# Four attention layers on eight cores: layer 1's query products moved ahead of its attention, and part of each group's maxima moved behind the value product

## The chip, the cores and the metric

The program runs on the 8 cores of one Trainium2 chip. Each core does one half (256 rows) of one of the four batch items' final output; two cores share an item and both compute layers 0 to 2 for all its 512 rows. No data passes between cores. The metric is the device time of the slowest core, in microseconds.

## The reference

Four blocks follow one another on a tensor `x` of 4 x 512 x 512, each with cross attention to `ctx` (4 x 512 x 512), all in float32:

```python
# layer 0: 16 heads of 32, layer norm before, MLP with 4 x 512 hidden behind
x = x + attention(layernorm(x) @ Wq, ctx @ Wk, ctx @ Wv) @ Wo;  x = x + gelu(layernorm(x) @ W1) @ W2
# layer 1: 32 query heads of 16 on 8 key heads, additive mask 512 x 512, norm behind
q, k, v = x @ Wq + bq, ctx @ Wk + bk, ctx @ Wv + bv
x = layernorm(softmax(q k^T / 4 + mask) v @ Wo + bo + x)
# layer 2: 16 heads of 32, keys and values from layernorm(ctx), gated
x = x + tanh(gate) * attention(x @ Wq, a @ Wk, a @ Wv) @ Wo
# layer 3: latents x ask the 1024 rows concat(ctx, x), key mask, rms norm, MLP
```

Softmax subtracts the row's maximum, so the maxima of all scores over the keys are needed before the exponentials.

## The kernel before

Everything stays in SBUF. The work of the whole program is one hand-ordered list, `STEPS`, which `layer_steps` builds layer by layer. Each engine's block walks this same list and takes its own part of every step, so the order of the list is the program order of PE, ACT, DVE, POOL and SP (the queue of most small DMAs) alike. They meet through semaphores.

Steps that matter here:

- `("q", n, u)`, `("k", ...)`, `("v", ...)`: a 128-column product of 12 matmuls, high and low halves of the operands (3 matmuls for each of 4 chunks). `("part", step, c)` is chunk c of it, three matmuls. ACT evicts q and k into one of the `parts` buffers (L1332) and makes its high half (L1340), POOL the low one (L932), and SP stacks them by DMA into `qs` or `ks`.
- A `unit` is a set of heads: 4 units in layers 0, 2 and 3, 8 in layer 1 (4 query heads each). For a unit all maxima come first. `emax` (L1113) scores two row tiles into the banks of the scores, and DVE reduces them (L1529 in layer 1, with the mask added; L1533 elsewhere). It is used ahead of the attention. `max` (L1123) scores one tile into one of two ring banks, DVE reduces it (L1547 in layer 1), and it is used inside the attention, for the units further on. `maxT` (L1134) transposes the unit's maxima on PE; DVE writes them negated in two halves (L1562, L1563), and SP sends them by two DMAs (L874 in layer 1, L871 elsewhere) into a row of the query stack. The first `score` of a unit waits for these DMAs (`mrow_in`).
- `score` (L1154): two matmuls, in layer 1 on top of a mask that ACT has copied into the bank (L1264), or, for slots 2 and 5 of a unit, with four more matmuls that add the mask (L1166, L1167). ACT takes the exponential (L1358, 1 us), then copies the mask for the score after next.
- `pv` (L1184): the value product of one group of keys. A group is (unit, kt), and the scores of group g+1 are issued in group g. `heads`: with the last key tile of a unit, ACT and DVE take the values and denominators (L1369, L1578 and on).

In layer 1 before: `xT`, q0, q1, v3 and v1 (v of layer 3, whose input `ctx` is at hand), ten pairs of `emax`, v2, then 32 groups. q2 and q3 stand in the fill of the attention, at places 30 and 65 (`Q1_AT`). `FILL[1]` says how many fill steps (max, maxT, q) each group gets.

Weights come in three slots; `with_splits` places each `load` (an ACT-issued DMA of 1 MB, L737) behind the last use of the slot's former weight, and the four `split` steps behind it. In a split ACT waits for the load and makes the high half of a chunk (L1320); DVE or POOL makes the low half (L741). The place of the first split comes from costs that the planner gives each step (`pe_time`: a product chunk 0.64, emax 0.43, max 0.22, maxT 0.3, score 0.43, pv 0.4) and a load time of 8.0:

```python
here = freed
while here < first and at[here] < at[freed] + LOAD_TIME:
    here += 1
```

Load 16 is layer 2's k weight, in the slot that layer 1's q weight leaves; load 17 is layer 2's v weight, behind v2.

## Time and profile before

| | us |
|---|---|
| median of 3 runs | 774.68 |
| lowest and highest | 772.53, 797.24 |
| the profiled execution, its own time | 780.77 |
| its span on the slowest core (6) | 778.6 |
| spans of the 8 cores | 766.7 to 778.6 |
| PE, DVE, ACT, POOL busy on core 6 | 682.1, 434.4, 376.2, 160.9 |

In the span of core 6, layer 0's attention takes about 69 to 131 us, its MLP 148 to 251, layer 1 251 to 441 (first exponential at 287.6, last value product at 439), layer 2's attention begins at 506, layer 3's at 638. The profile's "idle before" is the time that an engine stood before the instruction, and the arrow names what it was released by. The granted clock is a share of TensorE's full speed, 1.00 for 2.4 GHz and 0.50 for 1.2 GHz.

### The profile page before, as it was taken

How to read it: one execution, taken by the hardware profiler on the slowest of the kernel's cores; microseconds unless marked ns; L12 is line 12 of the kernel's file. 1: busy time of each engine (PE TensorE's matmuls, PEld its weight loads, DVE VectorE, ACT ScalarE, POOL GpSimd, SP SyncE). 2: the span in 40 equal slices, each digit the busy share in tenths (PEclk: the TensorE clock that was granted, in tenths of full speed). 3: DMA queues.
4: the chain of work that ended last, by engine and by line, in shares of the span. 5: the costliest groups of instructions: out<-in, count | busy, mean ns of one | idle time of the engine just before them, and what ended most of it. 6: DMA issues, size and time to landing. Idle time of an engine off the chain costs nothing.

```text
span 778.6 us, 10158 instructions; the slowest of 8 cores (766.7 to 778.6 us)
## 1 busy us (share of the span) xinstructions
PE 682.1 (88%) x3648; PEld 433.6 (56%) x3648; DVE 434.4 (56%) x820; ACT 376.2 (48%) x507; POOL 160.9 (21%) x140
## 2 busy tenths in 40 slices
PE   6778999899999878888788889879998889897798
PEld 4555334778888643333333466634357666554787
DVE  4757662568541376676664364936424833753663
ACT  5503664052431436777977424256625125752541
POOL 2303421112003700010321012736102111310100
PEclk9889999899999969999977999989999999999799
DMA  8396000483333610011100133770006636100440
GB/s 264 69 222 188 31 2 1 121 231 109 108 109 110 174 50 7 2 56 57 53 2 2 33 88 87 164 218 2 2 2 160 153 106 200 27 3 0 172 152 28
DMA packets 38479, 69.35 MB, mean 89 GB/s; under 512 B 3358, under 2 KB 6111, under 8 KB 38432
## 3 DMA queue, kind: packets, MB, share of 16 engines
q1 hardware_dynamic: 23120, 38.83, 19.9%
q10 hardware_dynamic: 15312, 29.89, 11.8%
q8 instruction: 31, 0.51, 0.3%
q14 instruction: 16, 0.13, 0.1%
HBM read 40.75 MB, written 0.52 MB: 53 GB/s over the span
## 4 chain that ended last, share of the span: by engine, by line
PE 59%; DVE 18%; DMA 9%; ACT 6%; issue 5%; POOL 1%; SPq 1%; ACTq 0%; DVEq 0%; POOLq 0%
PE bank L1005 8%; PE bank L1007 7%; PE bank L1006 7%; PE score_banks L1154 6%; PE bank L1123 5%; PE bank L1205 5%; DVE mcol L1533 5%; PE bank L1207 4%; PE bank L1184 3%; ACT pt L1358 3%; PE score_banks L1246 3%; PE score_banks L1248 3%; PE score_banks L1247 3%; DVE bank L1547 2%; DMA w<-in_down 2%
## 5 line engine op out<-in xcount | busy, mean ns | idle before, releaser
L1358 ACT ACTIVATE pt<-score_banks 128x1024 f32<-128x1024 f32 x160 | 159.6, 1019 | 96.0 <-PE score_banks L1154 80.7
L1547 DVE CUSTOM_DVE_ANT_0 bank<-bank,wide 128x512 f32<-128x512 f32 x108 | 73.4, 708 | 32.1 <-PE bank L1123 31.6
L1550 DVE TENSOR_REDUCE mcol<-bank 128x1 f32<-128x512 f32 x96 | 64.6, 686 | 47.5 <-PE bank L1123 46.8
L1320 ACT ACTIVATE w_high<-w 128x512 fp32r<-128x512 f32 (+1 forms) x116 | 67.1, 615 | 37.8 <-DMA w<-in_o 11.3
L1005 PE MATMUL bank<-x_high,w_high 128*128 128x512 f32 (+1 forms) x208 | 77.4, 372 | 3.8 <-ACT denT L1380 1.1
L1006 PE MATMUL bank<-x_high,w_low 128*128 128x512 f32 (+1 forms) x208 | 75.0, 361 | 0.0
L1007 PE MATMUL bank<-x_low,w_high 128*128 128x512 f32 (+1 forms) x208 | 74.8, 360 | 0.0
L741 POOL TENSOR_TENSOR w_low<-w,w_high 128x512 fp32r<-128x512 f32 (+1 forms) x44 | 53.6, 1234 | 80.1 <-ACT w_high L1320 79.8
L1533 DVE TENSOR_REDUCE mcol<-score_banks 128x2 f32<-128x1024 f32 x48 | 56.5, 1223 | 23.9 <-PE score_banks L1113 23.9
L932 POOL TENSOR_TENSOR part_full<-part_full,part_high 128x512 fp32r<-128x512 f32 (+1 forms) x21 | 26.5, 1263 | 175.8 <-ACT part_high L1340 175.8
L741 DVE TENSOR_TENSOR w_low<-w,w_high 128x512 fp32r<-128x512 f32 x72 | 53.1, 766 | 16.3 <-ACT w_high L1320 16.1
L1264 ACT ACTIVATE score_banks<-mask_raw 128x1024 f32<-128x1024 f32 x48 | 49.3, 1028 | 18.7 <-DVE mcol L1529 17.2
L1123 PE MATMUL bank<-ks 64*128 64x512 f32 x108 | 47.1, 493 | 12.3 <-DVE mcol L1547 10.6
L1205 PE MATMUL bank<-pt,v 128*32 128x512 f32 (+1 forms) x512 | 55.4, 504 | 1.4 <-ACT pt L1358 0.7
L1154 PE MATMUL score_banks<-qs,ks 99*128 99x512 f32 (+1 forms) x192 | 51.2, 373 | 5.8 <-ACT pt L1358 4.4
L1578 DVE STREAM_TRANSPOSE denT<-bank 128x512 f32<-128x512 f32 (+1 forms) x20 | 13.3, 663 | 74.9 <-PE bank L1207 50.2
L1207 PE MATMUL bank<-pt,ones 128*32 128x512 f32 (+1 forms) x512 | 53.9, 493 | 0.0
L1005 PEld LDWEIGHTS bank<-x_high,w_high 128*128 128x128 f32 x208 | 41.6, 200 | 14.3 <-issue 2.8
L1123 PEld LDWEIGHTS bank<-ks 64*128 64x128 f32 x108 | 19.4, 198 | 52.6 <-issue 52.2
L1154 PE MATMUL score_banks<-ks 64*128 64x512 f32 x128 | 40.1, 508 | 9.1 <-ACT score_banks L1264 5.0
L1006 PEld LDWEIGHTS bank<-x_high,w_low 128*128 128x128 f32 x208 | 41.7, 201 | 5.1
L1007 PEld LDWEIGHTS bank<-x_low,w_high 128*128 128x128 f32 x208 | 41.5, 199 | 5.4
(171 smaller groups left out, 1252.3 us busy)
## 6 DMA issues: line engine op xcount, KB each, us to landing
w<-in_up ACTq DMA_DIRECT2D x7, 1024.0 KB, 6.2
ks<-part_high SPq DMA_DIRECT2D x24, 256.0 KB, 4.3
w<-in_down ACTq DMA_DIRECT2D x6, 1024.0 KB, 5.3
ks<-pt SPq DMA_DIRECT2D x18, 256.0 KB, 4.0
w<-in_o ACTq DMA_DIRECT2D x4, 1024.0 KB, 8.9
qs<-part_high SPq DMA_DIRECT2D x14, 256.0 KB, 4.3
ks<-part_full SPq DMA_DIRECT2D x12, 256.0 KB, 4.5
w<-in_q ACTq DMA_DIRECT2D x3, 1024.0 KB, 6.9
```

Source lines behind the costliest of these rows:

```text
L741: return engine.tensor_tensor(low, whole, high.bitcast(F32), ALU.subtract)
L1005: nc.tensor.matmul(o, high, m_high, start=(c == 0), stop=False)
L1006: nc.tensor.matmul(o, low, m_high, start=False, stop=False)
L1007: last = nc.tensor.matmul(o, high, m_low, start=False, stop=(c == NC - 1))
L1123: nc.tensor.matmul(o[:, :], q_head(g, j)[rows, t * P:(t + 1) * P], k_of(g, h, kh)[rows, :], start=True, stop=True).then_inc(ring_full[Fals ...
L1154: last = nc.tensor.matmul(o, k_of(g, kt // NT, kh)[rows, kt % NT * P:(kt % NT + 1) * P], q_head(g, j)[rows, 0:L.queries], start=n != 1 or ...
L1205: nc.tensor.matmul(num[rows, 0:L.queries], v_at(n, kt)[:, f0:f0 + 32], p_, start=kt == 0, stop=kt == L.kt - 1)
L1207: last = nc.tensor.matmul(den[rows, 0:L.queries], ones[:, :], p_, start=kt == 0, stop=kt == L.kt - 1)
L1320: nc.scalar.activation(high_of[SLOT[i]][:, c, 0:width(i)], weight_slot(i)[:, c, :], ACT.Copy).then_inc(w_high_done, 1)
L1358: nc.scalar.activation(pt[:, i % PTB], score_banks[:, 2 * (i % 2):2 * (i % 2) + 2, :], ACT.Exp, scale=L.scale).then_inc(exp_done, 1)
L1533: nc.vector.tensor_reduce(mcol[:, g % 2, h, L.qt * j + t:L.qt * j + t + 2], early_bank(e), AX.X, ALU.max).then_inc(emax_done, 1)
L1547: nc.vector.tensor_tensor_reduce(bank[:, :], bank[:, :], wide[:, 0, t, :], 1.0, LOWEST, ALU.add, ALU.max, col).then_inc(free_of(step), 1)
```

## The change

Layer 1's q2 and q3 join v1 and v2 in the products ahead of the attention, woven with now twelve pairs of early maxima, which begin behind the twelfth quarter product. Their results lie in two more `parts` buffers (in `at` and `at_high`) until units 1 and 3 are through, since the query stack has room for two; their stacking on SP stands at `("heads", 1, 1)` and `("heads", 1, 3)`. In each group of layer 1 the fill past the third step now stands behind `pv` and `heads`, as in layers 0 and 2. In all layers the `maxT` that closes an early unit stands one step later (behind the next `emax`, or, for the last early unit, first in the fill). The four additions of the MLP bias on POOL (`biased`) move behind `up1`.

```diff
 WOVEN = ("q0 q1 v0 q2 v1 q3 v2 v3",
-         "q0 q1 v3 v1",
+         "q0 q1 v3 q2 q3 v1 v2",
...
-FIRST = (15, 15, 12, 20)
-EARLY = (16, 10, 16, 16)
-
-Q1_AT = (30, 65)
+FIRST = (15, 12, 12, 20)
+EARLY = (16, 12, 16, 16)
+
 K3_AT = (3, 5)
-FILL = ((3, 3, 4, 3, 4, 4, 2, 3, 4, 4, 0, 0, 0, 0, 0, 0),
-        (6, 5, 4, 5, 4, 5, 4, 5, 4, 4, 4, 5, 4, 5, 4, 5, 4, 4, 4, 5, 4, 4, 4, 5, 4, 4, 2, 0, 0, 0, 0, 0),
-        (3, 4, 3, 3, 4, 4, 3, 3, 2, 4, 1, 0, 0, 0, 0, 0),
-        (0, 0, 0, 2, 3, 2, 2, 1, 2, 0, 2, 1, 3, 3, 2, 2, 2, 1, 2, 2, 3, 1, 0, 0, 0, 0, 0, 0, 0, 0, 0, 0))
+FILL = ((4, 3, 4, 3, 4, 4, 2, 3, 4, 4, 0, 0, 0, 0, 0, 0),
+        (4, 4, 4, 4, 4, 4, 4, 4, 4, 4, 4, 4, 4, 4, 4, 4, 4, 4, 5, 4, 4, 4, 5, 4, 4, 4, 5, 0, 0, 0, 0, 0),
+        (4, 4, 3, 3, 4, 4, 3, 3, 2, 4, 1, 0, 0, 0, 0, 0),
+        (1, 0, 0, 2, 3, 2, 2, 1, 2, 0, 2, 1, 3, 3, 2, 2, 2, 1, 2, 2, 3, 1, 0, 0, 0, 0, 0, 0, 0, 0, 0, 0))
...
     def early(count):
-        return [[("emax", n, *p)] + closes(*p) for p in pairs[:count]]
+        out, closing = [], []
+        for p in pairs[:count]:
+            out.append([("emax", n, *p)] + closing)
+            closing = closes(*p)
+        return out
 
     def late(count):
-        out = []
+        out = closes(*pairs[count - 1])
...
-        first_unit = len([p for p in pairs if p[0] == 0])
-        steps += in_parts(woven, early(done)[:first_unit], FIRST[n])
-        steps += [s for piece in early(done)[first_unit:] for s in piece]
-        steps += [("part", v(2, 3), c) for c in range(NC - 1)] + [v(2, 3)]
+        steps += in_parts(woven, early(done), FIRST[n])
...
-    for place, step in {1: [(Q1_AT[0], q(2)), (Q1_AT[1], q(3))], 3: [(K3_AT[0], k(3)), (K3_AT[1], k(3, 1))]}.get(n, []):
+    for place, step in {3: [(K3_AT[0] + 1, k(3)), (K3_AT[1] + 1, k(3, 1))]}.get(n, []):
...
-        steps += part[0:1] + ahead[0:1] + part[1:2] + ahead[1:2] + (part[2:] if n in (1, 3) else part[2:3])
+        steps += part[0:1] + ahead[0:1] + part[1:2] + ahead[1:2] + (part[2:] if n == 3 else part[2:3])
         steps += ([("pv_half", n, u, kt)] if n != 1 else []) + [("pv", n, u, kt)]
...
-        steps += [] if n in (1, 3) else part[3:]
+        steps += [] if n == 3 else part[3:]
...
-        steps += [("xT", n, "mid", c) for c in range(NC)] + [("biased", n, "down")]
+        steps += [("xT", n, "mid", c) for c in range(NC)]
...
-            if n == 0 and name == "up1":
-                steps.append(("norm", 2, "ctx"))
+            if name == "up1":
+                steps += ([("norm", 2, "ctx")] if n == 0 else []) + [("biased", n, "down")]
...
-PARTS_OF = ((0, 1, 2, 3, 4, 5), (0, 1), (0, 1, 4), (0, 1, 2, 3, 4, 5))
+PARTS_OF = ((0, 1, 2, 3, 4, 5), (0, 1, 0, 6, 7), (0, 1, 4), (0, 1, 2, 3, 4, 5))
...
-             ("q", 0, 2): (("q", 0, 2), ("k", 0, 3, 0))}
+             ("q", 0, 2): (("q", 0, 2), ("k", 0, 3, 0)),
+             ("q", 1, 2): (), ("heads", 1, 1): (("q", 1, 2),), ("q", 1, 3): (), ("heads", 1, 3): (("q", 1, 3),)}
...
+        parts += [(at[:, c, :], at_high[:, c, :].bitcast(F32)) for c in (2, 3)]
...
-        split_stacked = [sem(f"split_stacked{i}") for i in range(2 + PTB)]
+        split_stacked = [sem(f"split_stacked{i}") for i in range(4 + PTB)]
```

## Rows read from the trace of the kernel before

**Rows 1.** The page, part 1: busy us, share of the span, instructions.
```profile
PE 682.1 (88%) x3648; PEld 433.6 (56%) x3648; DVE 434.4 (56%) x820; ACT 376.2 (48%) x507; POOL 160.9 (21%) x140
```

**Rows 2.** Busy time by stretch: us, busy of each engine, PEclk, DMA share, GB/s.
```profile
256.00:287.00 31.00, 24.84 (x91) 16.71 (x89) 16.74 (x47) 8.66 (x13) 13.76 (x12) 0.75 0.31 101
287.00:439.00 152.00, 126.76 (x580) 51.43 (x579) 92.48 (x251) 119.95 (x129) 20.38 (x16) 0.90 0.10 29
274.00:280.00 6.00, 3.18 (x8) 1.27 (x8) 6.00 (x21) 0.00 (x0) 0.24 (x1) 0.50 0.01 1
384.00:404.00 20.00, 17.51 (x71) 6.88 (x70) 12.35 (x34) 16.86 (x21) 8.90 (x7) 0.74 0.01 2
```

**Rows 3.** Timeline, layer 1's early stage: start us, us, engine, line, [idle before <-releaser].
```profile
257.95 0.19 PEld L1005 LDWEIGHTS bank<-x_high,w_high 128*128 128x128 f32 x1
...
269.36 0.81 PE L1113 MATMUL score_banks<-ks 64*128 64x512 f32 x4
...
274.21 0.79 PE L1113 MATMUL score_banks<-ks 64*128 64x512 f32 x2 [0.50 <-DVE mcol L1529]
...
275.51 0.80 PE L1113 MATMUL score_banks<-ks 64*128 64x512 f32 x2 [0.51 <-DVE mcol L1529]
...
284.49 1.97 ACT L1264 ACTIVATE score_banks<-mask_raw 128x1024 f32<-128x1024 f32 x2 [17.22 <-DVE mcol L1529]
...
287.64 1.02 ACT L1358 ACTIVATE pt<-score_banks 128x1024 f32<-128x1024 f32 x1 [1.18 <-PE score_banks L1154]
```

**Rows 4.** Landing of load 17 (L737, 285 to 300 us); chain and timeline, layer 2.
```profile
DMA to landing us min/median/max: 5.2/5.2/5.2
...
504.53 13.03 DMA w<-in_o
...
517.59 0.63 ACT L1320 ACTIVATE w_high<-w 128x512 fp32r<-128x512 f32 x1 [7.33 <-DMA w<-in_o]
```

**Rows 5.** Timeline of ACT, the exponential behind the first value product.
```profile
296.70 1.03 ACT L1358 ACTIVATE pt<-score_banks 128x1024 f32<-128x1024 f32 x1 [3.11 <-PE score_banks L1154]
```

**Rows 6.** Timeline of PE, value products of kt 0; the first matmul of q2.
```profile
313.35 1.06 PE L1184 MATMUL bank<-pt,vone 128*32 128x512 f32 x8
...
319.83 0.50 PE L1005 MATMUL bank<-x_high,w_high 128*128 128x512 f32 x1
...
333.76 1.40 PE L1184 MATMUL bank<-pt,vone 128*32 128x512 f32 x8
...
352.13 1.06 PE L1184 MATMUL bank<-pt,vone 128*32 128x512 f32 x8
```

**Rows 7.** Timeline at a unit's last group (unit 2, kt 3).
```profile
346.80 0.46 PE L1123 MATMUL bank<-ks 64*128 64x512 f32 x1 [0.18 <-DVE mcol L1547]
...
349.14 0.72 DVE L1578 STREAM_TRANSPOSE denT<-bank 128x512 f32<-128x512 f32 x1 [1.08 <-ACT at L1369]
...
350.07 1.02 ACT L1358 ACTIVATE pt<-score_banks 128x1024 f32<-128x1024 f32 x1 [1.06 <-PE score_banks L1167]
```

**Rows 8.** Timeline, last maximum, maxT and first score (unit 3); same score, unit 7.
```profile
339.73 0.49 PE L1123 MATMUL bank<-ks 64*128 64x512 f32 x1
...
341.11 0.27 PE L1134 MATMUL bank<-ident,mcol 128*16 128x128 f32 x1 [0.67 <-DVE mcol L1547]
...
344.48 0.50 PE L1154 MATMUL score_banks<-ks 64*128 64x512 f32 x2 [0.43 <-DMA ks<-nm_lo]
...
423.36 0.80 PE L1154 MATMUL score_banks<-ks 64*128 64x512 f32 x2 [1.55 <-DMA ks<-nm_lo]
```

**Rows 9.** Timeline at maxT in layer 0 (first unit) and layer 3 (both early units).
```profile
56.94 0.28 PE L1134 MATMUL bank<-ident,mcol 128*16 128x128 f32 x1 [1.32 <-DVE mcol L1533]
...
58.43 4.72 DVE L1533 TENSOR_REDUCE mcol<-score_banks 128x2 f32<-128x1024 f32 x4 [0.58 <-PE score_banks L1113]
...
616.16 1.22 DVE L1533 TENSOR_REDUCE mcol<-score_banks 128x2 f32<-128x1024 f32 x1 [0.90 <-PE score_banks L1113]
...
626.72 0.27 PE L1134 MATMUL bank<-ident,mcol 128*8 128x128 f32 x1 [2.34 <-DVE mcol L1537]
```

## Prediction

> **What bounds the kernel now.** I read first the page's busy shares, then busy time by stage, then the timeline of each stage that the diff touches. The page shows PE busy 88% of the span, DVE 56%, ACT 48% [rows 1]: TensorE's order of work is where a change counts, except where a stage shows otherwise. The stages do. In layer 1's attention (287 to 439 us) ACT is busy 119.95 of 152 us and PE 126.76, neither full [rows 2]: exponentials, mask copies, scores and maxima wait for one another in a ring. In the early stage of layer 1 (256 to 287 us) PE works at a mean clock of 0.75, and between 274 and 280 us at 0.50, the lower level of 1.2 GHz [rows 2]: PE's twelve-matmul products run out and only the early maxima are left, paced by DVE (one pair in 275.51 - 274.21 = 1.30 us) [rows 3]. So an edit is worth what it does to these waits, not to busy time.
>
> **Early stage.** Before, q0, q1, v3 and v1 run from 257.95 to 269.36, 2.85 us each; then come ten early maxima with PE idle between, then v2 at the slow clock; masks are placed from 284.49 and the first exponential runs at 287.64 [rows 3]. After, emaxes start one product earlier (266.5, or some 267.5 when q0's stacked rows have landed). Twelve of them last 12 x 1.30 = 15.6 us on DVE, plus 0.7 for v1's eviction and 0.6 for the transposed maxima: 284.5. PE fills the gaps with q2, q3 and v1 at full clock, v2 ends by 285, two mask copies (1.97 us) follow, and the first exponential starts at about 286.6: 1 us gained, with q2 and q3 already done.
>
> **The loads that follow.** q3 is the last user of the (1,q) weight, so load 16 moves up. Summing the planner's costs from q3 on: five emaxes 2.15, eight quarter products 5.12, maxT 0.30, one score 0.43 give 8.00 at the second score, just where the planner's 8.0 load time ends. So both loads (16 and 17) are issued at the first exponential, and ACT meets the first split of load 16 right behind the second exponential and its mask copy, 2 to 3 us later. A load issued alone here lands in 5.2 us [rows 4]: ACT then stands still for about 3 us, and behind it stand the third exponential, the mask copies, hence scores 4 onward on PE. The upper bound is in layer 2, where the same pattern exists: a load issued at 504.53 took 13.03 us, and ACT idled 7.33 before its split [rows 4]; here that would be 8 to 10 us. I take 3, as here only two loads share the queue. Against it: group 0 had six maxima ahead of its value product and ACT idled 3.11 us behind them [rows 5]; now three stand there. These two cancel. The splits themselves cost the same as where they were. Early stage in all: -1 us (bounds -3 and +7).
>
> **q2 and q3 out of the attention.** The value products of kt 0 of units 1, 2 and 3 start at 313.35, 333.76, 352.13 [rows 6], and q2 begins at 319.83: the unit with it takes 20.41 us, the one without 18.37. Twice 2.04 is -4.1 us. Their six stacking DMAs and two fills stay behind the same pv_done on SP, so no queue gets later; ACT's two evictions each and POOL's subtraction move to the early stage, where ACT and POOL have room [rows 2].
>
> **Maxima behind the value product.** In a group the fourth maximum waits for DVE to free its ring bank (0.18 us of idle at 346.80, and 0.65 from the third to the fourth), so pv starts 0.65 us earlier without it. But the maximum is issued anyway before the next score: net 0.4 us less between two groups' scores. Where ACT has slack this is nothing. It counts where ACT waits for PE, at kt 3: 1.06 us before the exponential at 350.07 [rows 7]. Seven unit ends x 0.4 = -3 us. Bounds: a loss of 3, since the fourth maximum now stands behind `heads` on DVE, whose transpose there begins only at 349.14 [rows 7]; a gain of 8, if 0.3 us comes back in each of 26 groups.
>
> **Transposed maxima that now come late.** This is the edit's price. Fill entries are 17 per unit (16 maxima and maxT) against four per group; the late list starts with nine for unit 1, so maxT of units 1 to 7 falls on entries 8, 25, 42, 59, 76, 93, 110. By the counts that is position 0, 1, 2, 3, 4, 4, 4 of groups 2, 6, 10, 14, 18, 22, 26, and positions 3 and 4 now lie behind pv. The first score of a unit, one group on, needs its DMA. From the last maximum (339.73) to maxT (341.11) pass 1.38 us, from maxT to that score (344.48) 3.37 [rows 8]. Before, maxT stood between the two scores and the wait was small, 1.55 us at the last unit, where it was largest [rows 8]. After, in units 5 to 7: pv 1.06, maximum, 1.38, 3.37, so the score starts 4.75 us behind the last maximum instead of 0.5. ACT would be busy for about 1.1 us of that: 3.1 us each. Unit 4: 2.1. Unit 3: 0.5. Sum 11.9. While PE stands, pv and the second score's bank become ready, and the wait of 1.06 at kt 3 shrinks: five times 0.8 back. I take +8 (bounds +4 and +16). Queued behind the waiting score on PE are the maxima, the second score and pv; ACT waits for the scores, DVE for the maxima.
>
> After PE's long wait at 272 to 280 us the clock was 0.50, and 384 to 404 us, with short ones, shows 0.74 [rows 2]. The Trainium skill, "TensorE: Matmul & The Clock Gate", section "HAM oscillation — how this bites in real kernels", says that a DMA wait between bursts of matmuls can lower the clock, so that the next burst starts slow. By that rule the four late scores would each be followed by matmuls of twice the length, and this term would be at its upper bound; by the row at 423.36 alone, where the wait is shorter, it would not.
>
> **Other layers.** maxT of the first unit now stands behind one more emax, that of the second behind the first score. In layer 0 PE idled 1.32 us before the transpose at 56.94, and DVE idled 0.58 before 58.43 and some 0.4 for the transpose (0.28 long, and two semaphores): -1.0 us [rows 9]; such idles of 1.32 stand before both transposes of layers 0 and 2. I take -1.0 and -0.8 for layer 0, -1.0 for layer 2 (its second is hidden by the 13.03 us load [rows 4]). In layer 3, where a combination stands before it, DVE's idle of 0.90 before 616.16 and some 0.5 for the transpose give -1.4, and PE's 2.34 at 626.72 goes as well [rows 9], as the value products there need nothing from it: -2.2. Sum -6.4 (bounds -3 and -8). The four bias additions behind up1 are read by the last addition of the MLP alone, and POOL is 21% busy [rows 1]; they lie beside the matmuls: 0. If that cover were gone they would cost their own few us.
>
> **The sum:** -1 - 4.1 - 3 + 8 - 6.4 = -6.5 us. The profiled execution took 780.8 us (span 778.6), 6 above the median of 774.7; the sum is a difference and I apply it to the median: 768.2, said as 768.
>
> **Rivals.**
> - The late maxima decide (slower or no gain). Place: the first score of units 4 to 7. At +16, with nothing from the pv order and -3 from the other layers: -1 - 4.1 + 0 + 16 - 3 = +8, so 782.6. It ends above before once this term passes 14.5. For: 3.37 us of latency is fixed by the rows. Against: ACT catches up. Chance 0.15, of it 0.04 above +2%.
> - The new order lifts attention to ACT's rate: -8 there, late maxima only +4, -7 elsewhere: -1 - 4.1 - 8 + 4 - 7 = -16, so 758.6. For: ACT has 32 idle us in the stage [rows 2]. Against: PE's ring takes the same time per group in either order. Chance 0.13.
> - ACT stands at the split of load 16 as long as in layer 2: 8 more, 776. For: row at 517.59 [rows 4]. Against: fewer transfers then. Chance 0.12.
> - The change does nothing that shows, gains in the other layers being hidden by waits for loads: 774. Chance 0.10.
> - Forecast 0.50, itself 763 to 773.
>
> The range leaves out half of the fast rival and of the slow one: 757 to 779. About 2% is what a measurement of this kernel tells from no change, here 15.5 us. Below 759.2 lie most of the fast rival, 0.10; above 790.2 0.04; within 0.86.
>
> **What would show it.** Right: first exponential near 286.6 with PE clock near 1.0 from 266 to 285; ACT idle of 2 to 4 us before a weight split just behind it; PE idle of over 2 us before the first scores of units 5, 6 and 7, released by the DMA of the negated maxima; DVE's early maxima in layers 0 and 3 without a gap at maxT. Wrong: units of 17 us or less; no DMA wait at those scores; low clock all through units 4 to 7; a split wait of 7 us.

## The result, and the profile after

The change makes the kernel slower: 788.33 us median against 777.59 for the kernel before in the same series, ratio 1.0135, 95% interval 1.0093 to 1.0176. The forecast was 768 with a range to 779. In the series of runs below the kernel before had medians of 777.6 to 794.5 us, so only ratios to the runs beside a kernel count, and stage times within a profile; differences in us are given where the kernel before took the same (777.6 to 777.8 in the first three series). Some executions of any kernel are some per cent longer, with a lower granted clock on the cores of one die: they stay out of the means, ratios and differences below, and of one profile (the held engine) only the other die is read.

The page after, part 1, answers to [rows 1]:

```profile
PE 684.4 (87%) x3648; PEld 430.8 (55%) x3648; DVE 431.8 (55%) x820; ACT 377.4 (48%) x507; POOL 160.3 (20%) x140
```

Busy time by stretch on its slowest core, core 1 (us, busy of each engine, PEclk, DMA share, GB/s), answers to [rows 2]:

```profile
256.00:287.00 31.00, 29.75 (x123) 18.43 (x123) 19.71 (x54) 12.39 (x21) 18.32 (x15) 1.00 0.38 111
287.00:439.00 152.00, 114.59 (x506) 44.05 (x506) 89.80 (x246) 107.72 (x114) 18.37 (x15) 0.83 0.10 29
```

Over the span busy times are as before: the work is the same. What changed is when it is done. The early stage is as forecast, PE full and at clock 1.00. In the 152 us from 287 on PE gets 114.59 us of work done where it did 126.76. Differences of instruction starts on ACT's timelines, each a mean over the 8 cores, say where the time lies (U0 to U6: first exponential of a unit of layer 1 to that of the next, U7 to its last):

```
stage (us, mean of 8 cores)                 before   after    forecast
start to layer 0's first exponential         70.75   68.04   -1.8, with the next
layer 0's attention                          57.71   61.00
layer 0's last exp. to x transposed, layer 1 123.55  124.15   0
x transposed to first exponential, layer 1   34.77   34.65   -1
layer 1's attention, U0 to U7               149.56  154.45   +0.9 (-4.1 - 3 + 8)
  of it U0 / U1 / U2 / U3         18.15 21.09 18.63 21.61 / 20.02 19.90 18.62 19.79
  of it U4 / U5 / U6 / U7         19.04 19.21 18.81 13.01 / 21.36 21.25 21.42 12.10
layer 1's last exp. to layer 2's first       68.79   69.87   -1.0
layer 2's attention                          59.05   58.41    0
layer 2's last exp. to layer 3's first       68.15   63.57   -3.6
layer 3's attention and the end             139.45  139.24    0
```

These sum to +1.6, the difference of the mean spans (771.8 and 773.4) of the two profiled executions. That of the kernel before was a long one (780.8 us). Over comparable runs (23 of the kernel before, from the series of the first experiments, and 3 of the changed one) the cores' mean is 768.0 before and 775.3 after, their slowest 775.3 and 785.6: 7.3 and 10.3 us more. Part of what the two profiles hide is layer 0's MLP, found with the last experiments.

The late transposed maxima, as PE's timeline of core 1 after has them (answers to [rows 8]):

```profile
370.24 1.06 PE L1186 MATMUL bank<-pt,vone 128*32 128x512 f32 x8
371.24 0.28 PE L1136 MATMUL bank<-ident,mcol 128*16 128x128 f32 x1
371.45 0.49 PE L1125 MATMUL bank<-ks 64*128 64x512 f32 x1
374.49 1.22 PE L1156 MATMUL score_banks<-ks 64*128 64x512 f32 x3 [2.55 <-DMA ks<-nm_lo]
...
376.07 1.93 PE L1186 MATMUL bank<-pt,vone 128*32 128x512 f32 x8
...
396.15 1.22 PE L1156 MATMUL score_banks<-ks 64*128 64x512 f32 x3 [2.67 <-DMA ks<-nm_lo]
...
417.46 0.73 PE L1156 MATMUL score_banks<-ks 64*128 64x512 f32 x3 [2.56 <-DMA ks<-nm_lo]
...
438.61 1.22 PE L1156 MATMUL score_banks<-ks 64*128 64x512 f32 x4 [3.03 <-DMA ks<-nm_lo]
```

Behind pv stand maxT, one maximum, then the first score of the unit, 3.25 us after maxT, with PE empty for 2.55 us. All as forecast. And the matmuls behind it are slow: pv takes 1.93 us for 1.06. The clock of that place (same columns as above):

```profile
372.00:376.00 4.00, 1.51 (x6) 0.83 (x6) 1.06 (x4) 1.29 (x2) 0.00 (x0) 0.71 0.03 8
376.00:380.00 4.00, 4.00 (x16) 1.52 (x15) 3.02 (x8) 2.29 (x3) 0.00 (x0) 0.50 0.16 20
```

At 0.50, the level of 1.2 GHz, PE is busy all 4 us. The Trainium skill, "TensorE: Matmul & The Clock Gate", section "HAM oscillation — how this bites in real kernels", says that a DMA wait between bursts of matmuls can lower the clock, so that the next burst starts slow. These rows agree: a wait of 2.55 us, then 0.50. Further down a kernel shows the same clock without such a wait.

The load that moved up (ACT's timeline of core 1), answering to [rows 4, 5]:

```profile
290.12 0.37 ACTq L739 DMA_DIRECT2D w<-in_k  x1
290.31 1.01 ACT L1360 ACTIVATE pt<-score_banks 128x1024 f32<-128x1024 f32 x1
...
296.14 0.63 ACT L1322 ACTIVATE w_high<-w 128x512 fp32r<-128x512 f32 x1 [2.84 <-DMA w<-in_k]
```

ACT stands for 2.84 us, against 3 in the forecast. In layer 3 the gaps at maxT are gone, as forecast (PE and DVE of core 1, to be held against [rows 9]):

```profile
625.81 0.27 PE L1136 MATMUL bank<-ident,mcol 128*8 128x128 f32 x1
644.71 0.27 PE L1136 MATMUL bank<-ident,mcol 128*8 128x128 f32 x1
...
627.67 8.35 DVE L1535 TENSOR_REDUCE mcol<-score_banks 128x2 f32<-128x1024 f32 x7
```

### The profile page after: what moved, and what is told of

It is laid out like the page before. It is cut to its first block, busy times and chain, and to the rows that moved or that the text cites. A ratio compares the mean times of both kernels' runs of the same rounds, so it can differ in the third digit from the quotient of the medians.

```text
span 785.2 us, 10156 instructions; the slowest of 8 cores (765.8 to 785.2 us)
## 1 busy us (share of the span) xinstructions
PE 684.4 (87%) x3648; PEld 430.8 (55%) x3648; DVE 431.8 (55%) x820; ACT 377.4 (48%) x507; POOL 160.3 (20%) x140
## 4 chain that ended last, share of the span: by engine, by line
PE 60%; DVE 13%; issue 10%; DMA 8%; ACT 5%; POOL 2%; SPq 1%; ACTq 0%; DVEq 0%; POOLq 0%
PE bank L1007 8%; PE bank L1008 7%; PE bank L1009 7%; PE score_banks L1156 6%; PE bank L1125 6%; PE bank L1207 5%; PE bank L1209 4%; PE bank L1186 4%; PE score_banks L1249 2%; PE score_banks L1250 2%; PE score_banks L1248 2%; PE score_banks L1115 2%; ACT pt L1360 2%; DVE mcol L1552 2%; DVE bank L1549 2%
## 5 line engine op out<-in xcount | busy, mean ns | idle before, releaser
L1549 DVE CUSTOM_DVE_ANT_0 bank<-bank,wide 128x512 f32<-128x512 f32 x104 | 70.6, 707 | 45.5 <-PE bank L1125 45.3
L743 DVE TENSOR_TENSOR w_low<-w,w_high 128x512 fp32r<-128x512 f32 x72 | 50.2, 725 | 17.2 <-ACT w_high L1322 16.9
L1125 PE MATMUL bank<-ks 64*128 64x512 f32 x104 | 44.1, 553 | 15.8 <-DVE mcol L1549 15.8
L1580 DVE STREAM_TRANSPOSE denT<-bank 128x512 f32<-128x512 f32 (+1 forms) x20 | 13.3, 663 | 75.4 <-PE bank L1209 49.6
L934 POOL TENSOR_TENSOR part_full<-part_full,part_high 128x512 fp32r<-128x512 f32 (+1 forms) x19 | 23.8, 1258 | 103.8 <-ACT part_high L1342 103.6
```

The lines of the kernel that those rows point to most:

```text
L743: return engine.tensor_tensor(low, whole, high.bitcast(F32), ALU.subtract)
L1125: nc.tensor.matmul(o[:, :], q_head(g, j)[rows, t * P:(t + 1) * P], k_of(g, h, kh)[rows, :], start=True, stop=True).then_inc(ring_full[Fals ...
L1549: nc.vector.tensor_tensor_reduce(bank[:, :], bank[:, :], wide[:, 0, t, :], 1.0, LOWEST, ALU.add, ALU.max, col).then_inc(free_of(step), 1)
```

## The experiments

### Each half of the attention edit undone alone, and two side terms

**Transposed maxima early again** (counts of layer 1 alone, changed kernel otherwise). The counts also put one maximum more into each of units 1 to 3 (groups 6, 10 and 14) and three fewer into the last group:

```diff
-        (4, 4, 4, 4, 4, 4, 4, 4, 4, 4, 4, 4, 4, 4, 4, 4, 4, 4, 5, 4, 4, 4, 5, 4, 4, 4, 5, 0, 0, 0, 0, 0),
+        (4, 4, 4, 4, 4, 4, 5, 4, 4, 4, 5, 4, 4, 4, 5, 4, 4, 4, 5, 4, 4, 4, 5, 4, 4, 4, 2, 0, 0, 0, 0, 0),
```

> The changed kernel, but each transposed maximum of layer 1's units stands between two scores again, as before, not behind pv. Theory A (the late maxima cost the time): the first scores of units 4 to 6 lose their wait for the DMA of the negated maxima (18.0 us of PE idle before scores in the changed kernel falls to under 8), units 4, 5 and 6 go from 21.4, 21.25, 21.4 us back to about 19, and the kernel takes 7 to 8 us less than the changed one: 780 us, ratio to before near 1.003. Rival B (the order of maxima behind pv costs the time): units stay near 21 and the kernel within 3 us of 788. Rival C (the clock falls for another reason): the waits go, but the units stay above 20.5 at a granted clock near 0.8.

Measured: 782.14 us median, ratio to before 1.0055 (1.0027 to 1.0083), 5.3 us less than the changed kernel's mean of 787.6. U4 to U6 take 19.74, 20.18 and 18.69; the first scores of units 1 to 6 no longer wait for the negated maxima. Theory A holds in place; of the 7 to 8 us that it expected 5.3 came. The first four units rose by 3.2 us, with stretches at clock 0.50 now in one unit, now in another of a core.

**Old order** (all maxima of a group ahead of pv, late counts kept):

```diff
-        steps += part[0:1] + ahead[0:1] + part[1:2] + ahead[1:2] + (part[2:] if n == 3 else part[2:3])
+        steps += part[0:1] + ahead[0:1] + part[1:2] + ahead[1:2] + (part[2:] if n in (1, 3) else part[2:3])
...
-        steps += [] if n == 3 else part[3:]
+        steps += [] if n in (1, 3) else part[3:]
```

> The changed kernel, but all maxima of a group of layer 1 stand ahead of its pv again, transposed maxima with them, counts per group as changed. Theory A (late maxima decide, the place behind pv is one part of their lateness): transposed maxima come 1.06 us (one pv) and the fill's rest earlier in units 4 to 7, 3 us back in all, against the 3 us that the new order was forecast to bring: within 2 us of the changed kernel, ratio 1.010 to 1.016. Rival B (the new order itself costs): units 1 to 6 fall to about 19.2 us each and the kernel takes 8 us less than the changed one, ratio near 1.003. Rival D (the new order brings time): 3 to 6 us more than the changed one, ratio 1.018 to 1.021.

Measured: 782.61 us, ratio 1.0044 (1.0009 to 1.0079), 6.3 less than the changed kernel. Units 0 to 6 fall by only 0.2 to 0.8 us (U4 to U6 21.13, 20.72, 20.67), and U7 rises by 1.2. The time is near rival B's, the units are not: it expected 19.2 in each. The trace shows something that none of the three expected. The first scores of units 4 to 6 wait only 0.4 to 0.5 us for the negated maxima, and the units stay long because PE works at half clock (core 0, PE's timeline and busy time by stretch):

```profile
359.89 0.27 PE L1136 MATMUL bank<-ident,mcol 128*16 128x128 f32 x1 [0.90 <-DVE mcol L1549]
360.09 1.93 PE L1186 MATMUL bank<-pt,vone 128*32 128x512 f32 x8
...
363.12 1.22 PE L1156 MATMUL score_banks<-ks 64*128 64x512 f32 x3 [0.38 <-DMA ks<-nm_lo]
```

```profile
360.00:364.00 4.00, 3.62 (x14) 1.28 (x15) 1.31 (x4) 2.22 (x4) 0.00 (x0) 0.51 0.01 4
364.00:368.00 4.00, 3.48 (x15) 0.69 (x13) 2.19 (x7) 2.92 (x3) 0.00 (x0) 0.50 0.01 4
```

On this core four such stretches of 10 us or more begin near 360, 381, 401 and 422 us, and through units 4 to 6 PE has no wait over 1.2 us on any core. What lowers the clock there stays open.

**The split later** (the load is issued where it was, but ACT meets it three groups later):

```diff
-LATE = {(2, "q"): ("xT", 2, "z", 0), (3, "v"): ("part", ("k", 3, 0, 1), 0), (3, "down0"): ("up", 3, 0, 0), (3, "up2"): ("up", 3, 0, 1)}
+LATE = {(2, "k"): ("score", 1, 1, 0), (2, "q"): ("xT", 2, "z", 0), (3, "v"): ("part", ("k", 3, 0, 1), 0), (3, "down0"): ("up", 3, 0, 0), (3, "up2"): ("up", 3, 0, 1)}
```

> The changed kernel, with the weight of layer 2's k products split three groups later in layer 1's attention, its load issued where it was. Theory: the 2.84 us in which ACT stands before that split behind the first exponentials goes, the first unit of layer 1 goes from 20.0 us to about 18, and the kernel takes 2 to 3 us less than the changed one: 786, ratio 1.010. Rival (group 0 stands for the masks and scores anyway): less than 1 us, ratio 1.013.

Measured: ratio 1.0107 (1.0060 to 1.0154), no different from the changed kernel. U0 does fall, from 20.02 to 16.80, and ACT no longer stands; but U1, U2 and U3 rise by 3.0, 1.9 and 1.4 us. On core 0 PE waits once and then works at half clock up to 334 us and beyond, over 20 us (PE's timeline, then busy time by stretch). DVE, for which it waits, had itself stood 3.12 us for ACT's eviction of the first unit (L1371), which on ACT stands behind two of the moved split chunks:

```profile
313.86 0.76 PE L1125 MATMUL bank<-ks 64*128 64x512 f32 x1 [3.07 <-DVE mcol L1549]
```

```profile
309.00:314.00 5.00, 1.93 (x10) 1.07 (x11) 2.02 (x5) 4.94 (x7) 1.40 (x2) 0.88 0.01 3
314.00:319.00 5.00, 4.49 (x18) 1.54 (x19) 2.87 (x9) 3.04 (x5) 3.56 (x3) 0.50 0.00 0
319.00:324.00 5.00, 5.00 (x16) 1.91 (x16) 1.82 (x6) 3.32 (x4) 0.22 (x1) 0.50 0.00 0
```

**Layer 0's transposed maxima back** to where they stood before:

```diff
+        if n == 0:
+            return [[("emax", n, *p)] + closes(*p) for p in pairs[:count]]
...
-        out = closes(*pairs[count - 1])
+        out = closes(*pairs[count - 1]) if n != 0 else []
...
-FILL = ((4, 3, 4, 3, 4, 4, 2, 3, 4, 4, 0, 0, 0, 0, 0, 0),
+FILL = ((3, 3, 4, 3, 4, 4, 2, 3, 4, 4, 0, 0, 0, 0, 0, 0),
```

> The changed kernel, with layer 0's transposed maxima placed as before, each right behind its own last early maximum. Layer 0's attention took 61.0 us changed against 57.7 before, after a first exponential that came 2.7 us earlier. Theory A (the earlier first exponential only meets the same loads earlier, and waits for them): first exponential near 70.8 us again, attention near 57.7, sum within 1 us of the changed kernel, ratio 1.012 to 1.014. Rival (the moved closings disturb that attention by themselves): sum 3 us less, ratio near 1.009. Rival (they do bring the 1.8 us forecast, the attention is longer for another reason): 2 us more, ratio 1.016.

Measured: ratio 1.0106 (1.0069 to 1.0144), 786.0 against 787.6 us on average. The first exponential comes at 69.62 us and the attention takes 57.63: 127.3 for 129.0. By the profiles the edit costs 1 to 2 us where 1.8 were forecast as a gain; the ratios don't tell it from nothing. In the five kernels with it up to here and in the next section the attention takes 60.8 to 61.8 us, in those without 57.6 to 57.9, so its early start is given back; what the extra wait is was not tried. (In the last series the attention took 63.1 and 64.7 us in two kernels without the edit, so these figures compare only within the earlier ones.)

### Both undone, and one alone

**Both halves undone:**

```diff
-        (4, 4, 4, 4, 4, 4, 4, 4, 4, 4, 4, 4, 4, 4, 4, 4, 4, 4, 5, 4, 4, 4, 5, 4, 4, 4, 5, 0, 0, 0, 0, 0),
+        (4, 4, 4, 4, 4, 4, 5, 4, 4, 4, 5, 4, 4, 4, 5, 4, 4, 4, 5, 4, 4, 4, 5, 4, 4, 4, 2, 0, 0, 0, 0, 0),
...
-        steps += [] if n == 3 else part[3:]
+        steps += [] if n in (1, 3) else part[3:]
```

> The changed kernel with both edits of its layer 1 attention undone: transposed maxima early, and all maxima ahead of pv; the early q2 and q3 and the edits in the other layers stay. Over their fast runs the changed kernel took 787.6 us, with early transposed maxima 782.2, with the old order 781.3. Theory A (two costs of different places, they add): 787.6 - 5.4 - 6.3 = 776, ratio to before 0.998. Rival B (both make the same wait shorter): 780, ratio 1.004, no better than either alone. Units 4 to 6 near 18.7 us in both; by A the first four units are under 76.5 us together, by B they are above 79 since stalls come back as half-clock stretches.

Measured: 768.03 us, ratio 0.9867 (0.9824 to 0.9910): 20.4 us less than the changed kernel's mean (767.2 for 787.6), where the two alone had given 5.3 and 6.3. Both theories fall. Layer 1's attention takes 138.03 us; five units in a row run at 17.4 and 16.6 on most cores. With one fault left it took 152.18 or 152.30, with both 154.45. So **in this stage either half alone costs 14 us, and the second only 2 more**; of the slowest core's time either costs 14 to 15 us, the second 5 to 6.

**The new order alone**, on the kernel before:

```diff
-        steps += part[0:1] + ahead[0:1] + part[1:2] + ahead[1:2] + (part[2:] if n in (1, 3) else part[2:3])
+        steps += part[0:1] + ahead[0:1] + part[1:2] + ahead[1:2] + (part[2:] if n == 3 else part[2:3])
...
-        steps += [] if n in (1, 3) else part[3:]
+        steps += [] if n == 3 else part[3:]
```

> The kernel before with one part of the change alone: in each group of layer 1 the maxima past the third stand behind pv; counts, q products and transposed maxima as before. Theory B (the new order itself costs, as the changed kernel with the old order was 6.3 us faster and each of its units 0.3 to 0.7 us shorter): 3 to 5 us more, ratio 1.004 to 1.006. Forecast's theory (0.4 us gained at each unit end): 3 us less, ratio 0.996. Rival N (the order costs only where the transposed maxima are late): ratio 0.999 to 1.001.

Measured: 799.21 us, ratio 1.0273 (1.0236 to 1.0309): slower than the whole change, and far beyond all three expectations. Its attention takes 167.99 us for 149.56. Its groups are fuller than the changed kernel's (up to three fill steps behind pv, against one or two). The groups of lines in the attention, 287 to 439 us (busy us, mean ns | idle before, and what ended it), the kernel before, core 6:

```profile
L1358 ACT ACTIVATE pt<-score_banks 128x1024 f32<-128x1024 f32 x64 | 64.0, 1014 | 28.6 <-PE score_banks L1167 14.5 <-PE score_banks L1154 14.1
L1123 PE MATMUL bank<-ks 64*128 64x512 f32 x108 | 47.1, 493 | 12.3 <-DVE mcol L1547 10.6 <-DMA ks<-krows 1.0 <-ACT part_full L1332 0.4
```

and with the new order alone, core 0, where the same 152 us hold only 52 of the 64 exponentials:

```profile
L1358 ACT ACTIVATE pt<-score_banks 128x1024 f32<-128x1024 f32 x52 | 52.2, 1015 | 43.0 <-PE score_banks L1167 31.8 <-PE score_banks L1154 11.1
L1123 PE MATMUL bank<-ks 64*128 64x512 f32 x104 | 40.7, 509 | 27.1 <-DVE mcol L1547 24.2 <-DMA ks<-krows 2.8
```

PE's wait for DVE at the maxima goes from 10.6 to 24.2 us, and ACT's wait for scores grows by as much (28.6 to 43.0). Where the waits fall is seen in one group. New order, early transposed maxima (the changed kernel with them early), core 3:

```profile
365.10 1.07 PE L1186 MATMUL bank<-pt,vone 128*32 128x512 f32 x8
366.10 0.49 PE L1125 MATMUL bank<-ks 64*128 64x512 f32 x2
367.53 0.47 PE L1125 MATMUL bank<-ks 64*128 64x512 f32 x1 [0.94 <-DVE mcol L1549]
367.65 0.58 PE L1156 MATMUL score_banks<-ks 64*128 64x512 f32 x2
```

Both halves undone, core 0:

```profile
365.16 0.47 PE L1125 MATMUL bank<-ks 64*128 64x512 f32 x1 [0.18 <-DVE mcol L1549]
365.56 1.06 PE L1186 MATMUL bank<-pt,vone 128*32 128x512 f32 x8
366.56 0.50 PE L1125 MATMUL bank<-ks 64*128 64x512 f32 x1
366.56 0.73 PE L1156 MATMUL score_banks<-ks 64*128 64x512 f32 x2
366.90 0.39 PE L1125 MATMUL bank<-ks 64*128 64x512 f32 x1
367.13 0.39 PE L1156 MATMUL score_banks<-ks 64*128 64x512 f32 x2
```

The maxima use two ring banks. In the old order third and fourth maximum stand ahead of pv, and while pv runs for 1.06 us DVE empties both banks: the next two maxima start without a wait, and so do the scores between them. In the new order DVE has only one maximum to reduce while pv runs. Then two maxima in a row fill both banks at 366.10, the next must wait 0.94 us for DVE, and a score stands behind it. (This is a group of five steps: fourth and fifth fill the banks, and it is the first score of the next group that waits. In a group of four it is the fourth step and the first of the next group, and the second score waits.) So the wait for a bank moves from ahead of pv to ahead of a score, and it grows, as the table below shows: 25.7 us for 14.8 in the whole attention, some 0.4 us a group. That ACT has slack ahead of pv and none ahead of a score is argued from the order, not measured by itself.

What each half costs, taken apart (layer 1's attention from first to last exponential, mean of 8 cores, us). The stage's time is PE's busy time and its idle time together. The same matmuls are busy for longer at a granted clock of 0.50. DVE stands for waits for maxima, DMA for waits for the negated maxima:

```
                                      stage   PE idle   by DVE   by DMA   PE busy   at clock 0.50
kernel before                         149.5     24.9     14.5      2.8     124.8      28.2
new order alone, on it                167.9     44.1     34.6      3.5     124.1      42.2
changed kernel                        154.4     39.1     18.1     13.2     115.8      38.4
  transposed maxima early again       152.1     33.0     25.7      0.7     119.7      46.5
  old order again                     152.2     24.8     14.2      4.1     128.0      62.3
  both undone                         138.0     23.8     14.8      1.6     114.7      22.2
```

(The first two have q2 and q3 in the stage, the others ahead of it.) Against the kernel with both undone, the new order adds 9.2 us of waits and 5.0 of slower matmuls. The late counts, with the transposed maxima late, add 1.0 us of waits and 13.3 of slower matmuls: alone they cost by the clock and not by the wait that was forecast. Together the two add 15.3 us of waits, 11.6 of them for the DMA, and only 1.1 of slower matmuls. Why the clock stays low longer where PE waits less is not shown by any run.

**Layer 3's part alone**, on the kernel before:

```diff
+        if n != 3:
+            return [[("emax", n, *p)] + closes(*p) for p in pairs[:count]]
+        out, closing = [], []
+        for p in pairs[:count]:
+            out.append([("emax", n, *p)] + closing)
+            closing = closes(*p)
...
+        out = closes(*pairs[count - 1]) if n == 3 else []
...
+        (1, 0, 0, 2, 3, 2, 2, 1, 2, 0, 2, 1, 3, 3, 2, 2, 2, 1, 2, 2, 3, 1, 0, 0, 0, 0, 0, 0, 0, 0, 0, 0))
```

> The kernel before with one part of the change alone: in layer 3 the transposed maximum of the first unit stands behind one more early maximum, that of the second behind the first score, and k3 one place later. Theory: the stage from layer 2's last exponential to layer 3's first takes 63.5 us instead of 68.2 on every core, and as no core waits for another the whole goes down by as much: 773, ratio 0.994. Rival (the end stage or the attention takes it back): ratio 0.998 to 1.002.

Measured: ratio 0.9936 (0.9911 to 0.9960), 5.1 us less; the stage takes 63.61 us. The theory holds: a gain of 4.6 us, where 3.6 were forecast.

**Both undone, and layer 0's part too**, which adds to the kernel with both undone:

```diff
+        if n == 0:
+            return [[("emax", n, *p)] + closes(*p) for p in pairs[:count]]
```

> As the kernel with both edits of layer 1's attention undone, and layer 0's transposed maxima placed as before too; what stays is the early q2 and q3, layers 2 and 3, and the four bias additions. Theory: 1.5 us less than with layer 0's edit, as its attention falls from 61.0 to 57.6 us while its first exponential comes 1.5 later; ratio near 0.997, and units 0 to 3 of layer 1 without q products save 4 us on cores without a half-clock stretch. Rival (stalls behind the weight split early in layer 1 lower the clock and eat the 4 us of the q products): ratio 1.000 to 1.004.

Measured: 766.05 us, ratio 0.9861 (0.9825 to 0.9898), mean core 1.2 us below the kernel with layer 0's edit. The direction fits; 1.2 us is inside the intervals.

### The q products or the counts

The q products were forecast at -4.1, but with both faults gone the attention is 11.5 us below before. The counts had changed too: a unit's group of five entries is now its third, where it was its fourth. The square, counts alone on the kernel before:

```diff
-        (6, 5, 4, 5, 4, 5, 4, 5, 4, 4, 4, 5, 4, 5, 4, 5, 4, 4, 4, 5, 4, 4, 4, 5, 4, 4, 2, 0, 0, 0, 0, 0),
+        (6, 5, 5, 4, 4, 5, 5, 4, 4, 4, 5, 4, 4, 5, 5, 4, 4, 4, 5, 4, 4, 4, 5, 4, 4, 4, 2, 0, 0, 0, 0, 0),
```

> The kernel before with the counts of its layer 1 attention shifted: in every unit the group with five entries is the third, with the transposed maximum, in place of the fourth, so one maximum per unit moves one group ahead; q products stay where they are. With both edits of its attention undone the changed kernel needs 138.0 us from first to last exponential of layer 1 against 149.6 before, where the forecast gave q2 and q3 4.1 us. Theory A (the rest is in the counts): units 4 to 6 go from 19.0, 19.2, 18.8 to about 17.5 each, and the kernel takes 6 to 7 us less than before, ratio 0.992. Rival B (the rest is in the q products and the splits of the weight that stood in units 4 and 5): ratio 0.999 to 1.001, units 6 unchanged.

Measured: ratio 0.9993 (0.9961 to 1.0025), attention 149.05 us. Counts alone bring nothing.

The old counts with the q products early:

```diff
-        (4, 4, 4, 4, 4, 4, 5, 4, 4, 4, 5, 4, 4, 4, 5, 4, 4, 4, 5, 4, 4, 4, 5, 4, 4, 4, 2, 0, 0, 0, 0, 0),
+        (4, 4, 4, 4, 4, 4, 4, 5, 4, 4, 4, 5, 4, 4, 4, 5, 4, 4, 4, 5, 4, 4, 4, 5, 4, 4, 2, 0, 0, 0, 0, 0),
```

> The other half of the square: q2 and q3 early, both edits of the attention undone, but the five-entry group is the fourth of each unit, as in the kernel before. With it third the kernel took 767.2 us over its fast runs and 138.0 us from first to last exponential. Theory A (counts): 6 to 7 us more, 774, ratio 0.995, units near 18.7. Rival B (q products and splits): within 1.5 us of 767, ratio 0.987, units at 16.6 and 17.4.

Measured: ratio 0.9898 (0.9865 to 0.9931), attention 143.40 us, most units near 18. Theory A expected 6 to 7 us more, rival B none; 5 came. So of the 11.5 us the early q products (with four maxima fewer inside the attention, and the splits of a weight moved from the middle to its start) bring 6, and the counts 5 more, but only once those are out. The units are again not additive.

**The later split** in the kernel with both halves and layer 0's part undone:

```diff
-LATE = {(2, "q"): ("xT", 2, "z", 0), (3, "v"): ("part", ("k", 3, 0, 1), 0), (3, "down0"): ("up", 3, 0, 0), (3, "up2"): ("up", 3, 0, 1)}
+LATE = {(2, "k"): ("score", 1, 1, 0), (2, "q"): ("xT", 2, "z", 0), (3, "v"): ("part", ("k", 3, 0, 1), 0), (3, "down0"): ("up", 3, 0, 0), (3, "up2"): ("up", 3, 0, 1)}
```

> The kernel with layer 1's attention and layer 0's transposed maxima undone (766.3 us over its fast runs, ratio 0.986), and in it the splits of the first weight loaded in layer 1's attention stand three groups later. In it the first two units take 18.9 and 19.5 us where units 2 to 6 take 16.6 to 17.5. Theory A (ACT waits for the load at the first split): first two units together 35 to 36 us, ratio 0.983. Rival B (the wait is where masks and scores start, or the splits stop the ring wherever they are, as they did in the changed kernel): first two units together 38 us or more, ratio 0.986 to 0.989.

Measured: ratio 0.9793 (0.9739 to 0.9846), attention 136.2 for 138.3 us, the first two units 35.7 for 38.5. Theory A holds: the same edit that brought nothing in the changed kernel brings 2 to 3 us in the stage here. (The ratio of the kernel without it is 0.9861, 0.9825 to 0.9898; the intervals overlap a little.)

### The price of a held engine

```diff
+        held = sem("held")
...
+                        for _ in range(3 if step == ("score", 1, 4, 3) else 0):
+                            nc.scalar.activation(pt[:, i % PTB], score_banks[:, 2 * (i % 2):2 * (i % 2) + 2, :], ACT.Exp, scale=L.scale
+                                                 ).then_inc(held, 1)
+                            act.wait_ge(held, _ + 1)
```

> The kernel before, but at one score of layer 1 (unit 4, fourth score) the exponential is executed four times, so that ACT is held 3.1 us longer at one place of the whole program. It adds work and changes no value. Theory A (a long wait of PE lowers its clock and the next stretch runs at 0.50): units 4 and 5 together take 38.2 us before; they rise by 3 plus 3 to 4 us, to about 45, with a clock of 0.50 behind the held place on most cores. Rival B (a stall costs its own length, or less where ACT catches up): 38.2 + 3 = 41 us or less, and no stretch at 0.50 there. The time of the kernel: ratio 1.008 by A, 1.003 by B.

Only the exponential of that one score is repeated; its result is the same each time. Measured: 788.19 us against 785.48, too few comparable runs for an interval. On core 0 the fifth and sixth unit take 20.8 and 20.4 us for 18.9 and 18.6. The hold and PE's wait behind it (timelines of ACT and PE), core 0:

```profile
369.04 3.12 ACT L1360 ACTIVATE pt<-score_banks 128x1024 f32<-128x1024 f32 x3
...
373.27 0.49 PE L1155 MATMUL score_banks<-ks 64*128 64x512 f32 x2 [2.04 <-ACT pt L1363]
```

Busy time by stretch, core 0:

```profile
372.00:376.00 4.00, 2.73 (x16) 1.20 (x16) 1.08 (x5) 3.94 (x5) 0.00 (x0) 1.00 0.00 0
388.00:392.00 4.00, 2.09 (x6) 0.77 (x10) 3.63 (x10) 3.75 (x5) 2.73 (x4) 0.69 0.02 4
392.00:396.00 4.00, 4.00 (x17) 1.95 (x10) 1.53 (x6) 1.60 (x2) 1.14 (x1) 0.50 0.00 0
```

and core 1, where the hold begins at 370.9:

```profile
372.00:376.00 4.00, 2.56 (x12) 0.93 (x7) 1.65 (x6) 3.93 (x4) 0.00 (x0) 0.52 0.14 54
376.00:380.00 4.00, 4.00 (x16) 1.75 (x17) 1.30 (x4) 3.02 (x5) 0.00 (x0) 0.62 0.00 0
```

On cores 0 and 2 the clock stayed at 1.00 behind a wait of PE of 2.04 us. On cores 1 and 3 it fell to 0.50 during the hold, with waits of only 1.44 and 1.40 us. Fifth and sixth unit together rise from 38.0 to 41.8 us on these four cores (41.2 and 41.3 without the slow stretch, 42.4 twice with it): 3.1 us of hold cost 3 to 5, where Theory A expected 6 to 7 and 0.50 on most cores, and rival B 3 and no such stretch. The numbers are nearer B, and neither holds in full. Between 387 and 401 us all four cores have a slow stretch; the kernel before has one near there too (383 to 395 us), on three of the four half as long. When a wait lowers the clock, as at 313.86 above, stays open.

### The four bias additions

In one series layer 0's MLP took 66.9 and 67.0 us (first to last activated chunk) in the two kernels with the additions behind up1, and 63.7 and 63.8 in the two with them ahead. The profile of the kernel before has 65.8, that of the changed one 66.9. The normalization's multiply on DVE and the additions on POOL, before and after (core 0 of each):

```profile
L964 POOL TENSOR_TENSOR x<-x,row_a 128x512 f32<-128x512 f32 x4 | 6.5, 1654 | 22.7 <-DMA row_a<-in_L_xattn_proj_b 22.7
L1439 DVE TENSOR_SCALAR v<-v,mv,rstd 128x512 f32<-128x512 f32 x4 | 2.2, 547 | 1.2 <-POOL rstd L921 1.1
```

```profile
L1441 DVE TENSOR_SCALAR v<-v,mv,rstd 128x512 f32<-128x512 f32 x4 | 5.7, 1413 | 1.2 <-POOL rstd L923 1.1
L966 POOL TENSOR_TENSOR x<-x,row_a 128x512 f32<-128x512 f32 x4 | 5.5, 1416 | 0.0
```

The additions were costed as beside the matmuls, but they run beside DVE, and the two engines take turns (on core 0 after, a multiply starts at 187.6, 189.1, 190.6 and 192.0 us, an addition at 187.5, 188.8, 190.2 and 191.6): four multiplies of 1413 ns for 547, 3.5 us in which DVE makes no low halves of weights. The Trainium skill, "SBUF — State Buffer", section "Who interferes with whom", says that DVE's second port pair is shared with GpSimd under an exclusive lock and that a tensor-scalar can take it; the equal 1.41 us of both rows agree.

Back ahead of the MLP, in the kernel with the later split:

```diff
-        steps += [("xT", n, "mid", c) for c in range(NC)]
+        steps += [("xT", n, "mid", c) for c in range(NC)] + [("biased", n, "down")]
...
-                steps += ([("norm", 2, "ctx")] if n == 0 else []) + [("biased", n, "down")]
+                steps.append(("norm", 2, "ctx"))
```

> The fastest kernel so far (layer 1's attention and layer 0's transposed maxima undone, splits three groups later; ratio 0.979), and the four bias additions stand before the MLP again. Theory A (behind up1 they run on POOL beside the normalization on DVE, whose multiply takes 1413 ns in place of 546, and the low parts of the weights come late): layer 0's MLP stage falls by 3.2 us on every core, ratio 0.975. Rival (that stage differs by the loads of the chip): no change in it, ratio 0.979.

Measured: 772.01 us against 794.51, ratio 0.9750 (0.9689 to 0.9812). The lowest ratio of the study, below the kernel before and the changed one; that it is below the 0.9793 of the kernel without this edit lies within the intervals. And the move alone, on the kernel before:

```diff
-        steps += [("xT", n, "mid", c) for c in range(NC)] + [("biased", n, "down")]
+        steps += [("xT", n, "mid", c) for c in range(NC)]
...
+            if name == "up1":
+                steps += ([("norm", 2, "ctx")] if n == 0 else []) + [("biased", n, "down")]
```

> The kernel before with one part of the change alone: the four bias additions of the MLP stand behind up1, in layer 0 right behind the normalization of the context. Theory A: the multiply of that normalization takes 1.4 us for 0.55, layer 0's MLP stage 3.2 us more, ratio 1.004. The forecast (they lie beside the matmuls): ratio 1.000, stage unchanged.

Measured: ratio 1.0032 (0.9992 to 1.0072). The MLP takes 69.3 us in this kernel and 65.4 in the one with the additions back ahead, in the same series, and the multiply 1416 and 547 ns. The 3 to 4 us are clear in the profiles; the ratio alone would not show them.

## Why the prediction was wrong

- **Early stage, -1.** The clock of 1.00 and the load's wait (2.84 us for 3) came as forecast, the gain did not: from transposed x to the first exponential it brought 0.1. The stall's cancelling by fewer maxima in group 0 did not come: U0 rose by 1.9.
- **q2 and q3, -4.1.** Direction right, 6 measured, together with four maxima and the splits moved.
- **Maxima behind the value product, -3 (bounds -8 and +3). This is the step that failed.** It cost 14 us beside early transposed maxima (152.18 against 138.03), 9.2 of it waits of PE and 5.0 slower matmuls, and 18 on the kernel before, all of it waits (44.1 us for 24.9). The failed sentence is "the maximum is issued anyway before the next score: net 0.4 us less between two groups' scores", and with it "PE's ring takes the same time per group in either order". It counted what PE issues and not when DVE frees the two banks: the wait of 0.65 us ahead of pv was the cheapest place for it, and it moved, longer, ahead of a score. [rows 7] show such a wait, 0.18 us ended by DVE, and it was read as time saved.
- **Late transposed maxima, +8 (+4 to +16).** Place, units and latency were right in the changed kernel (waits of 2.55 to 3.03 us, 3.25 us from maxT). Yet taken back there they gave only 2.3 us of the stage. With the old order they cost 14.3 (152.30 against 138.03), inside the bounds but by another path: the waits for the DMA grow by 2.5 us, and the rest is slower matmuls, 62.3 us at clock 0.50 for 22.2. The term left the clock out and named it for its upper bound alone. The reading behind that sentence was wrong too: it speaks of PE's long wait at 272 to 280 us, but [rows 3] show waits of 0.50 us in that stretch at 0.50, just as the old-order kernel shows slow stretches in units whose waits are all under 1.2 us. How much of the 14.3 is the place of the transposed maxima and how much that of the other maxima that the counts move was not separated; the group of five steps one group later costs 5 by itself (143.40 against 138.03).
- **The sum.** Each was added as if alone. Together the two cost 16.4 (154.45 against 138.03), not 28, and not the +5 of the forecast (-3 + 8). The waits add up and more (9.2 and 1.0 apart, 15.3 together); the slower matmuls do not (5.0 and 13.3 apart, 1.1 together). With counts and q products, -11.5 + 16.4 = +4.9, which is the row of the table; the forecast had +0.9.
- **Other layers, -6.4.** Layer 3 gave -4.6, more than forecast. Layer 0 cost 1 to 2 us by the profiles instead of giving 1.8; no ratio shows it. Layer 2 showed nothing: +1.1 ahead of its attention in the profiles, in which the kernels differ by as much among themselves.
- **Bias additions, 0.** Missed: 3 to 4 us in the profiles. The cover named was the matmuls, the engine that pays is DVE. The stage table hid it, as the profiled execution before had a long MLP (65.8 us, where two other kernels with the additions ahead took 63.7 and 63.8).
- **The rival "the late maxima decide"** had the right sign, and its 782.6 was nearest, but by luck in part: it gave the new order nothing, which alone costs as much as the late maxima.

## What to carry to other kernels

In a ring of few banks what matters is what runs while the banks are emptied: keep the long instruction behind the last two producers, and let a wait stand ahead of work that has slack, never ahead of what the next engine needs. Price a wait and the clock apart: PE's idle time and its busy time for the same matmuls show which of the two an edit costs. When two edits disturb the same loop, undo both before judging either: here each undone alone gave 5 to 6 us, both together 20. A piece moved "beside the matmuls" has to be checked against the engine that shares its data path, not against the bound engine.

## What the runs showed that was not expected

- DVE's multiply of 128x512 takes 547 ns alone and 1413 ns beside POOL's additions, and these then take the same 1416 ns (1654 before).
- A wait of PE of 2.6 to 3.1 us was followed by 0.50 clock in some places (376 to 380 us, 314 to 334 us), one of 2.04 us was not, and in the old-order kernel PE worked at 0.50 for 62 of 152 us, and no core has a wait of PE over 1.2 us in units 4 to 6. Whether a unit has such a stretch differs from core to core of one run: U1 takes 19.2 on five cores of the changed kernel and 23.5 on another. With that spread the slowest core lost 10.3 us where the mean lost 7.3.
